# Attention denominators of the second batch: from transposes and spreads to a way through DRAM

## What was changed

The second batch no longer calls `recip(1)`, `den_transpose(1)`, `r_transpose(1)`, `r_rows(1)` and `spread(8..15)`. Its denominators are copied to SBUF as before, written by SyncE to DRAM (`dscr`), read back as 128 partitions x 32, inverted by VectorE (`recip_cols`), written to DRAM (`rscr`), and loaded twice with 4 heads of 512 values repeated over 128 partitions (`rb0`, `rb1`, 1 MB each in SBUF) into ring slots. `q_norm` of heads 8 to 15 reads them from there. These calls, and the splits that follow, move to stages 2 and 3, four heads in each; ScalarE's `q_hi` comes behind `route_exp` of the stage. In the ring's order mod5 now precedes fw0, and lb has a place of its own behind fw1.

```diff
@@ -51,11 +51,15 @@
 MOD_STEPS = {2: 2, 8: 3, 10: 4, 15: 5}
 LN1_STEPS = {5: (4, 5), 6: (6, 7)}
 FOLD_STEPS = {12: (0, 1), 13: (2, 3), 14: (4, 5), 15: (6, 7)}
-ITEMS = ["mod0", "mod1", "wq0", "mod2", "wq1", "mod3", "mod4", "fw0", "mod5", "fw1", "lb"]
+ITEMS = ["mod0", "mod1", "wq0", "mod2", "wq1", "mod3", "mod4", "mod5", "fw0", "fw1", "rb0", "rb1"]
+LB_AT = 3 * HID
 
 
 def build(nc, x_d, c_d, wmod_d, wq_d, bq_d, z_d, wo_d, m_d, fw_d, lb_d, fb_d, map_d, out_d):
     with ExitStack() as ctx:
+        dscr = nc.dram_tensor("dscr", (HEADS, S), F32, kind="Internal").ap()
+        rscr = nc.dram_tensor("rscr", (HEADS, S), F32, kind="Internal").ap()
+
         def sb(name, shape, dt=F32):
             return ctx.enter_context(nc.sbuf_tensor(name, shape, dt))
 
...
@@ -199,6 +204,8 @@
         def slot(name):
             return item[name] % RING
 
+        lb_raw = ring[:, slot("fw1"), LB_AT:LB_AT + HID]
+
         def landed(eng, name):
 
             eng.wait_ge(ring_in[item[name] % RING], 16 * (item[name] // RING + 1))
...
@@ -223,16 +230,16 @@
                 if n >= RING:
                     released(ITEMS[n - RING])
                 dst = ring[:, n % RING, :]
-                i = int(name[-1]) if name != "lb" else 0
+                i = int(name[-1])
                 if name.startswith("mod"):
                     src = wmod_d[MODS[i][1]]
                 elif name.startswith("wq"):
                     src = wq_d[i]
+                elif name.startswith("rb"):
+                    src = rscr[4 * i:4 * i + 4, :].rearrange("h s -> (h s)").unsqueeze(0).broadcast_to([P, SLOT])
                 elif name.startswith("fw"):
                     dst = dst[:, 0:2 * FW].rearrange("p (k n) -> p k n", k=2)[:, :, 0:FW - 1]
                     src = fw_d[:, 2 * i:2 * i + 2, :]
-                else:
-                    dst, src = dst[:, 0:HID], lb_d
                 if name == "wq0":
                     dst, src = dst[:, 2 * KC * D:SLOT], src[:, 2 * KC * D:SLOT]
                 sp.dma_start(dst, src).then_inc(ring_in[n % RING], 16)
@@ -255,7 +262,18 @@
             sp.dma_start(fbias[:, :], fb_d.broadcast_to([P, FW])).then_inc(bias_in, 16)
             for a in range(2):
                 sp.dma_start(wosum[:, 4 * a:4 * a + 4, :], wo_d[0][:, a]).then_inc(wo_in[0][a], 16)
-            for name in ITEMS[5:]:
+            for name in ITEMS[5:10]:
+                load(name)
+            sp.dma_start(lb_raw, lb_d).then_inc(lb_in, 16)
+            sp.wait_ge(den_sb, 2)
+            for a in range(2):
+                sp.dma_start(dscr[4 * a:4 * a + 4, :], hn[a::32, 0, :]).then_inc(den_out, 16)
+            sp.wait_ge(den_out, 32)
+            sp.dma_start(rcol[:, :], dscr.rearrange("h (q c) -> (h q) c", q=P // HEADS)).then_inc(den_in, 16)
+            sp.wait_ge(rc_ready, 1)
+            sp.dma_start(rscr.rearrange("h (q c) -> (h q) c", q=P // HEADS), rcol[:, :]).then_inc(r_out, 16)
+            sp.wait_ge(r_out, 16)
+            for name in ITEMS[10:]:
                 load(name)
             for t in range(TILES):
                 if t < TILES - 1:
@@ -354,10 +372,10 @@
                 raw = ring[:, slot(f"fw{k // 2}"), 0:2 * FW].rearrange("p (k n) -> p k n", k=2)[:, k % 2, 0:FW - 1]
                 pool.tensor_tensor(flo(k)[:, 0:FW - 1], raw, fhi[:, k, 0:FW - 1].bitcast(F32),
                                    ALU.subtract).then_inc(fwl_ready, 1)
-            landed(pool, "lb")
-            pool.tensor_scalar(lbs[0], ring[:, slot("lb"), 0:HID], 1.0, 1.0, ALU.mult, ALU.mult).then_inc(lbh_ready, 1)
+            pool.wait_ge(lb_in, 16)
+            pool.tensor_scalar(lbs[0], lb_raw, 1.0, 1.0, ALU.mult, ALU.mult).then_inc(lbh_ready, 1)
             pool.wait_ge(lbh_ready, 1)
-            pool.tensor_tensor(lbs[1], ring[:, slot("lb"), 0:HID], lbs[0].bitcast(F32), ALU.subtract).then_inc(lbl_ready, 1)
+            pool.tensor_tensor(lbs[1], lb_raw, lbs[0].bitcast(F32), ALU.subtract).then_inc(lbl_ready, 1)
             def residual(t):
                 pool.wait_ge(fg_ready, 2 * t + 2)
                 pool.tensor_tensor(x_sb[:, t, :], et[:, ffn_et(t), :], x_sb[:, t, :], ALU.add).then_inc(res_ready, 1)
@@ -365,7 +383,7 @@
             for s in range(TILES):
                 rstd(2 + s, 1, s, s + 1)
                 shift(s)
-                for n in {1: (9,), 2: (11, 13), 3: (15,)}.get(s, ()):
+                for n in {2: (9, 11), 3: (13, 15)}.get(s, ()):
                     q_lo(n - 1)
                     q_split(n)
                 if s >= 3:
@@ -407,7 +425,7 @@
 
             def ln2_apply(t):
                 if t == 0:
-                    act.wait_ge(denT_done, B)
+                    act.wait_ge(den_out, 32)
                 act.wait_ge(t_done, TILES + t - 1)
                 act.wait_ge(shift_ready, t + 1)
                 act.activation(ln_tile(TILES + t), x_sb[:, t, :], ACT.Identity, bias=rs[:, 1, 2, t:t + 1],
@@ -454,7 +472,7 @@
 
             def r_rows(b):
                 act.wait_ge(rT_done, b + 1)
-                act.wait_ge(gate_done, 2 * b + 2)
+                act.wait_ge(gate_done, 2)
                 act.activation(rrow[:, :], ps_den[:, :], ACT.Copy).then_inc(rrow_ready, 1)
 
             def mw_hi(h):
...
@@ -514,11 +534,8 @@
                 mw_hi(h)
 
             for s in range(TILES):
-                if s in (0, 1):
-                    (den_rows, r_rows)[s](1)
-                if s in (2, 3):
-                    q_hi(4 * s)
-                    q_hi(4 * s + 2)
+                if s == 0:
+                    den_rows(1)
                 if s >= 2:
                     bias_init(s - 2)
                 if s >= 1:
@@ -528,6 +545,9 @@
                 ln2_apply(s)
                 if s >= 2:
                     route_exp(s - 2)
+                if s in (2, 3):
+                    q_hi(4 * s)
+                    q_hi(4 * s + 2)
             bias_init(TILES - 2)
             ln2_tile(TILES - 1)
             bias_init(TILES - 1)
@@ -637,10 +657,22 @@
                 dve.tensor_scalar(dst[:, :, :, 0:2], hi.bitcast(F32), 1.0, None, ALU.mult).then_inc(r_ready, 1)
                 dve.tensor_tensor(dst[:, :, :, 2:4], r, hi.bitcast(F32), ALU.subtract).then_inc(r_ready, 1)
 
+            def recip_cols():
+
+                dve.wait_ge(den_in, 16)
+                dve.tensor_scalar(rcol[:, :], rcol[:, :], EPS_DEN, None, ALU.add).then_inc(den_eps, 1)
+                dve.wait_ge(den_eps, 1)
+                dve.reciprocal(rcol[:, :], rcol[:, :]).then_inc(rc_ready, 1)
+
             def q_norm(n):
                 b, h = divmod(n, HEADS)
-                dve.wait_ge(bc_done, n + 1)
-                dve.tensor_tensor(sig[b][:, h, :], sig[b][:, h, :], bc_bank(n)[:, :], ALU.mult).then_inc(qn_ready, 1)
+                if b == 0:
+                    dve.wait_ge(bc_done, n + 1)
+                    r = bc_bank(n)[:, :]
+                else:
+                    landed(dve, f"rb{h // 4}")
+                    r = ring[:, slot(f"rb{h // 4}"), :].rearrange("p (h s) -> p h s", h=4)[:, h % 4, :]
+                dve.tensor_tensor(sig[b][:, h, :], sig[b][:, h, :], r, ALU.mult).then_inc(qn_ready, 1)
 
             def q_lo(n):
                 b, h = divmod(n, HEADS)
@@ -759,7 +791,7 @@
                 step(dve.tensor_reduce(w8, wt[:, :, :], AX.X, ALU.add))
                 step(dve.tensor_scalar(w8s, w8, sms[:, t % 2, 0, 2:3], SCALING, ALU.mult, ALU.mult))
                 if t == 0:
-                    dve.wait_ge(rT_done, B)
+                    dve.wait_ge(rT_done, 1)
                 else:
                     dve.wait_ge(hwT_done, t)
                 dve.tensor_tensor(hw.rearrange("p (e r) -> p e r", e=E),
@@ -787,22 +819,20 @@
                 if s == 0:
                     gate_finish(2)
                     gate_finish(3)
-                    recip(1)
                 attn_out(s)
                 stats(TILES + s, 1, s)
+                if s == 0:
+                    recip_cols()
                 if s == TILES - 1:
                     ln2_lo(s - 1)
                 if s >= 3:
                     hw_lo(s - 3)
                 if 1 <= s < TILES - 1:
                     ln2_lo(s - 1)
-                for n in {1: (8, 9, 10), 2: (11, 12, 13)}.get(s, ()):
+                for n in {2: range(8, 12), 3: range(12, 16)}.get(s, ()):
                     q_norm(n)
                 if s >= 2:
                     route_max(s - 2)
-                if s == 2:
-                    q_norm(14)
-                    q_norm(15)
                 if s >= 3:
                     ffn_out(s - 3)
                 if s >= 2:
@@ -872,7 +902,7 @@
             def ln2_transpose(t):
                 pe.wait_ge(hn_ready, TILES + t + 1)
                 if t == 0:
-                    pe.wait_ge(rrow_ready, 2)
+                    pe.wait_ge(den_sb, 2)
                 else:
                     pe.wait_ge(full_ready, TILES + t - 2)
                 for k in range(KC):
@@ -927,10 +957,8 @@
                 b, h = divmod(n, HEADS)
```

(32 more changed lines are left out.)

## What the kernel has to compute

```python
mod = (_silu(c) @ wmod).reshape(2, 6, 1, -1)          # sa, ca, ga, sb, cb, gb
h = _layernorm(x) * (1 + ca) + sa
q = (h @ Wq.T + bq).reshape(b, s, H, D)
sig_q = jax.nn.elu(q) + 1.0
q_sel = sig_q[:, :, ::G, :]                            # 8 heads
num = jnp.einsum('bshd,hde->bshe', q_sel, M)
den = jnp.einsum('bshd,hd->bsh', q_sel, z)[..., None] + EPS
out_heads = jnp.repeat(num / den, G, axis=2)
x = x + ga * (out_heads.reshape(b, s, H * D) @ Wo.T)
h = _layernorm(x) * (1 + cb) + sb
x = x + gb * ffn(h)       # h @ base_W.T + b + sum_e w_e * (h @ A_e.T) @ B_e.T * 2, w from a router
```

## The kernel as it stood

| | |
|---|---|
| median of 3 runs | 185.48 us |
| profiled execution, and its span | 185.07 us, 183.2 us |
| busy share of the span: TensorE, VectorE, ScalarE, GpSimd | 91%, 65%, 43%, 43% |
| granted TensorE clock | full speed in all 40 slices |
| chain that ended last, shares | TensorE 70%, VectorE 14%, DMA 5%, issue 4% |
| start of `project(2)`, (3), (4), (5) | 101.55, 112.06, 123.23, 133.65 us |
| one matmul of `project` after the other | 0.23 us |
| ScalarE copy of one head (`q_hi`) | 0.63 us |
| load of lb into the ring, 256 KB, issue to landing | 2.6 us |

### Its profile

The page is one execution under the profiler, slowest core; times in us unless marked ns, Lnnn a source line. Parts: engine busy times, 40 slices in busy tenths (PEclk is TensorE's granted clock), DMA queues, the critical chain, the costliest instruction groups (busy, mean ns, idle before and its releaser), DMA issues.

```text
span 183.2 us, 2452 instructions
## 1 busy us (share of the span) xinstructions
PE 166.9 (91%) x852; PEld 127.7 (70%) x852; DVE 119.3 (65%) x279; ACT 78.9 (43%) x162; POOL 78.5 (43%) x97
## 2 busy tenths in 40 slices
PE   6685879999999999999996999999999999998780
PEld 2143548887566866556674888898989989897770
DVE  2576986569662477755796375587864656466673
ACT  3025362539925565275102683443544425164520
POOL 2109999601110364427972279729320503232023
PEclk9999999999999999999999999999999999999999
DMA  4999999999999992000100000000110010101004
GB/s 145 382 353 414 413 418 424 363 218 206 222 309 213 248 244 45 4 2 0 57 0 0 0 4 0 0 0 0 63 44 13 0 61 0 59 0 57 0 0 172
DMA packets 6315, 23.60 MB, mean 129 GB/s; under 512 B 1184, under 2 KB 1184, under 8 KB 4384
## 3 DMA queue, kind: packets, MB, share of 16 engines
q1 hardware_dynamic: 5440, 17.17, 24.3%
q0 software_dynamic: 864, 6.29, 16.7%
HBM read 21.36 MB, written 2.10 MB: 128 GB/s over the span
## 4 chain that ended last, share of the span: by engine, by line
PE 70%; DVE 14%; DMA 5%; issue 4%; ACT 3%; POOL 1%; SPq 1%; ACTq 0%; DVEq 0%
PE bank L894 22%; PE bank L967 20%; DMA ring<-wmod_dram 5%; PE bank L983 4%; PE bank L946 4%; PE bank L985 4%; PE bank L984 4%; PE bank L1004 3%; PE bank L837 2%; PE bank L934 2%; PE bank L879 2%; PE bank L909 2%; DVE HT L575 2%; DVE stat L561 1%; DVE gates L618 1%
## 5 line engine op out<-in xcount | busy, mean ns | idle before, releaser
L894 PE MATMUL bank<-HT,WQ 128*128 128x512 f32 x192 | 48.9, 401 | 3.7 <-ACT HT L393 1.9
L894 PEld LDWEIGHTS bank<-HT,WQ 128*128 128x128 f32 x192 | 35.0, 188 | 16.8 <-issue 5.5
L393 ACT ACTIVATE hfull<-bank,mods 128x128 f32<-128x128 f32 (+1 forms) x38 | 16.6, 505 | 21.8 <-PE bank L879 20.3
L967 PE MATMUL bank<-MW_hi,ql 128*128 128x512 f32 x64 | 25.0, 391 | 0.0
L625 DVE SCALAR_TENSOR_TENSOR sig<-bank,bqs,et 128x512 f32<-128x512 f32 x16 | 12.0, 749 | 17.3 <-ACT et L440 17.3
L983 PE MATMUL bank<-WQ,HT 128*128 128x328 f32 x64 | 21.2, 331 | 2.0 <-DVE HT L575 1.1
L438 ACT ACTIVATE et<-bank,bqs 128x512 f32<-128x512 f32 x16 | 11.0, 686 | 26.0 <-PE bank L894 23.4
L985 PE MATMUL bank<-WQ,HT 128*128 128x328 f32 x64 | 20.0, 313 | 0.0
L284 POOL TENSOR_SCALAR rs<-mv 128x1 f32<-128x1 f32 (+1 forms) x10 | 2.5, 247 | 35.9 <-DVE mv L563 35.8
L575 DVE TENSOR_TENSOR HT<-hfull,HT 128x512 fp32r<-128x512 f32 x16 | 13.2, 841 | 6.9 <-ACT HT L427 5.6
L363 POOL TENSOR_TENSOR x_sb<-et,x_sb 128x512 f32<-128x512 f32 x7 | 9.1, 1295 | 17.7 <-DVE et L781 17.7
(11 more groups left out here) (134 smaller groups left out, 333.7 us busy)
## 6 DMA issues: line engine op xcount, KB each, us to landing
ring<-wmod_dram SPq DMA_DIRECT2D x6, 1024.0 KB, 9.3
wosum<-wo_dram POOLq DMA_DIRECT2D x6, 1024.0 KB, 11.5
x_sb<-x_dram SPq DMA_DIRECT2D x8, 256.0 KB, 7.2
wosum<-wo_dram SPq DMA_DIRECT2D x2, 1024.0 KB, 13.6
out_dram<-x_sb SPq DMA_DIRECT2D x8, 256.0 KB, 2.0
ring<-fw_dram SPq DMA_DIRECT2D x2, 655.0 KB, 10.7
ring<-wq_dram SPq DMA_DIRECT2D x2, 512.0 KB, 10.3
ring<-wq_dram SPq DMA_DIRECT2D x1, 1024.0 KB, 9.7
```

The lines of the kernel that those rows point to most:

```text
L393: return act.activation(dst, src, ACT.Identity, bias=mods[:, 2 * layer, k, b:b + 1], scale=mods[:, 2 * layer + 1, k, b:b + 1])
L894: ins = pe.matmul(ps_main[u % 2][:, :], WQ[:, w, h, k, :], HT[:, b, half, k, :], start=(half == 0 and k == 0 and w == 0), stop=(half == 1 ...
L967: ins = pe.matmul(ps_main[t % 2][:, :], lhs, MW[w][:, h, :], start=(h == 0 and a == 0 and w == 0), stop=(h == HEADS - 1 and a == 1))
```

## On the chip

New time over old: 1.0255, so slower.

The changed kernel takes 189.9 us (median of 4 runs, 189.04 to 190.45) where the kernel before takes 185.6 beside it: the ratio is 1.0255, with a 95% interval of 1.0213 to 1.0297. The profiled execution took 189.04 us with a span of 186.2 us (before 185.07 and 183.2). Slower by 4.3 us, where 0.8 us was forecast.

A forecast was written before the change was run, and what follows sets the result against it. TensorE was taken to set the pace from the second token stage; 4.4 us gained before the fifth projection, given back by its wait for late splits, with 0.8 us lost: 186.3 us, range 184.4 to 188.8.

The forecast's parts named there:

- 0.8 us was forecast: Whole kernel: the 4.4 us gained are given back and 0.8 us lost, giving 186.3 us.
- this wait, and its length: Fifth projection: TensorE starts at 118.8, then stands idle some 5 us for GpSimd's splits of heads 12 to 15.
- The gain: Before the fifth projection: transposes, reciprocals and spreads off TensorE's stream, VectorE 2.0 us freer; 4.4 us gained.
- the expected 98.4: Start of the third projection: near 98.4 us instead of 101.55.
- The DRAM way's times: Second batch's denominators through DRAM: four transfers of 2 to 2.5 us, repeated loads landing near 103 and 106.
- GpSimd begins the last splits near 121.5: Heads 12 to 15 after the fourth projection: GpSimd starts near 121.5, two pairs of 3.3 us each, to 128.1.
- the 120.0: End of VectorE's last products: 113.7, plus 2.4 output and statistics, 1.4 low parts, 2.5 for four products.
- the forecast end of the projection (129.5): Fifth projection: its last two heads take 1.4 us after the splits end at 128.1, ending near 129.5, before 128.75.

## Afterwards

### Why the prediction was right in its main mechanism and wrong in its size

**Main cause.** TensorE stands about 5 us (4.75 and 0.39) within the fifth projection, waiting for GpSimd's splits of heads 12 to 15, whose products the change put behind the fourth projection's output. It reached that projection 4.0 us sooner than before (119.19 for 123.23) and left it 3.0 us later (131.70 for 128.75). With that wait alone taken away and the amount of work left as it was, the kernel took 182.1 us instead of 189.9, and 185.8 for the kernel before. The prediction had this wait, and its length: it expected TensorE to stand idle some 5 us there.

**The gain was nearly right.** The prediction expected 4.4 us by the start of the fifth projection from the transposes and spreads taken off TensorE and the 2.0 us taken off VectorE; 4.0 came. One loss stands at the start: VectorE's addition to `x_sb` took 1.58 us instead of 0.69 beside GpSimd's split of `lb`, and the third projection began at 99.20 instead of the expected 98.4. Half of this came back by the fifth.

**The DRAM way's times were right, partly by luck.** The prediction expected the two repeated loads near 103 and 106 us, before their use near 107. They were issued at 98.4 and 98.8, landed 4.4 and 6.5 us later, and were first used at 108.2. Its terms were off both ways: the load of the denominators and the store of their reciprocals took 1.6 and 1.4 us where 2 to 2.5 were put, VectorE took up the reciprocals only at 96.40, some 2.7 us after the denominators had landed, which was in no term, and the first repeated load took 4.4 us instead of 2.5. Added to the kernel before with nobody reading them, the transfers left it at 185.6 us (ratio 1.0014).

**The step that failed: GpSimd begins the last splits near 121.5.** It began at 123.60. The prediction dated this from the end of the fourth projection: VectorE takes the output at once, then its statistics, two low parts and four products (120.0 by its terms), then the router's maximum and exponent and ScalarE's copy (1.3 us). The traces show two parts that were left out.

- VectorE's products ended at 121.79, 1.8 us after the 120.0. The fourth projection ended at 114.28 instead of 113.7. VectorE took its output only at 115.43, for it was still in the router of the first tile: beside GpSimd's splits of heads 8 to 11, which the change had put there, three small router operations took 1.22, 0.66 and 0.93 us, and 0.17, 0.28 and 0.23 in the kernel before. From the output on, the prediction's terms held (6.4 us for 6.3). No run takes this part away by itself: it is read from the two traces.
- From the end of the products to the first split it was 1.8 us instead of 1.3. Ahead of the copy, ScalarE's order has the fourth layer-norm tile, which waits for GpSimd's statistics, and these stand behind GpSimd's earlier splits and took 2.9 us beside VectorE's products. With one operand of VectorE's products in PSUM the statistics took 1.5 us, the first split came 1.1 us after the products, and the kernel took 1.010 times the kernel before instead of 1.0255. So this part put off the first split by 0.7 us; what else made that kernel faster was not traced.

With the two copies put ahead of both the layer-norm tile and the router's exponent, the last splits were released 2.0 us sooner and the kernel took 187.4 us (1.008 times the kernel before). This order takes away more than the prediction left out, for the exponent was in its sum. The two savings overlap and were not tried together.

**A term that was missing: the engines hold each other up.** Both parts of the failed step have this in them, the first as far as the two traces side by side show. The prediction priced the products at 0.61 us each from a kernel in which they read one operand from PSUM; the change moves that operand to SBUF. In the changed kernel four still cost the same (2.48 us), and GpSimd's statistics beside them paid (2.9 us instead of 1.5). Beside GpSimd's splits four of them took 3.57 and 3.99 us instead of 2.49 when all were put one stage earlier, and 2.48 and 2.47 there with the operand in PSUM (186.2 and 184.3 us for the whole kernel). The Trainium skill, "SBUF — State Buffer", section "SBUF: two separate sides", says that a VectorE operation with two SBUF inputs and a GpSimd operation that reads SBUF exclude each other on a shared pair of ports. By that rule, moving the operand is enough to start the conflict, and the traces agree in both directions: with the operand back in PSUM, VectorE's four products fell from 3.99 to 2.47 us, and GpSimd's statistics from 2.9 to 1.5.

**A second term that was missing: the clock.** With the wait the granted clock fell from 2.4 to 1.2 GHz: the matmuls after it follow at 0.43 us instead of 0.23. In the first profile it was still full in the wait (1.00 from 124 to 126 us) and fell just after the matmuls had begun again at 126.86 (0.76 from 126 to 128, 0.50 from 128 to 130). This hit heads 12 and 13, mostly hidden behind the wait for heads 14 and 15, and cost some 0.3 us. In another execution of the same kernel it fell within the wait (0.82 from 124 to 126 us) and reached into the last heads: the splits were done at 131.0 and the projection ended at 133.0, some 0.6 us more than the 1.4 of full speed. No such fall stands in that stretch of the kernel before, nor of the kernel whose fifth projection doesn't wait (1.00 from 120 to 134 us in both), nor of the one profiled with the copies put first, whose waits were shorter (2.93 and 1.56 us).

**The sum.** In the first pair of profiles, 2.2 us lie between the forecast end of the projection (129.5) and the measured one (131.7): 1.9 for the splits that end at 129.98 instead of 128.1, 0.3 for the clock. With the forecast 0.8 this gives the span's 3.0. That alone would have made about 188.5 us out of 185.5; measured were 189.9, and the cause of the other 1.3 stays open. About 1.0 lies outside the span (the time was 2.5 to 3.05 us above the span in four runs; in the profiled run of the kernel before it was 1.9), and the other three spans of the changed kernel were 0.6 to 1.4 us longer than the profiled one. In a second timing the changed kernel lost 4.4 us in the span and 0.5 outside it (medians); its profile stood 1.1 us behind the first profile already before the second layer norm began, ahead of everything told here. The time above the span was 2.1 to 3.0 us for the kernel before with the same traffic and 1.8 to 2.0 (medians) for the edited kernels with the same DRAM way, so the DRAM way alone does not explain it.

### What to carry to other kernels

Work that leaves the limiting engine and returns through others must be dated at its last consumer: list, for each engine on the way, everything that stands before it in that engine's order, with what those instructions wait for in turn. Take as the start of such a sum the moment the next engine is free, not the moment its input is ready: here they were 1.15 us apart. A wait of some microseconds on TensorE can cost more than itself, since the matmuls behind it may run at half clock: here 0.3 to 0.6 us on a wait of 4.7, and nothing in the profile with a wait of 2.9. When an operand moves from PSUM to SBUF, or work of GpSimd moves in time, look what the other of the two engines does at that moment.

### What the runs showed of the hardware that was not expected

- A repeated load of 1 MB into SBUF from 8 KB of DRAM landed in 4.4 us, and a second behind it in 6.5; the two together moved up to 444 GB/s in slices of 1.1 us. The same traffic added to the kernel before left it at 185.6 us.
- A small store to DRAM landed in 1.4 us and a small load in 1.6, less than the 2 to 2.5 that had been allowed for each.
- GpSimd's operation on one value per partition took 1.34 us instead of 0.27 beside VectorE's products with two SBUF inputs, and 0.27 beside the same products with one input in PSUM.
